# Causal attention with a latent key/value: pairing the diagonal key tiles of a query group into shared steps

### Which function is being tuned?

```python
xn = layernorm(x)
# attention, 16 heads of 64, of which 32 columns take part
q = rms_norm((xn @ Wq) per head)                  # 64 per head, the first 32 are used
kv = xn @ Wkv                                     # 128 latent columns
k = rms_norm((kv @ Wk) per head);  v = (kv @ Wv) per head      # 32 each
scores = einsum('bhtr,bhsr->bhts', q[..., :32], k) / 8
probs = softmax(where(s > t, -inf, scores))
att = pad(einsum('bhts,bhsd->bhtd', probs, v)) @ Wo
# linear layer on operands rounded to a 6-bit grid, in blocks of 32 with a scale
ffn = dequant(mx_quantize(xn)) @ dequant(mx_quantize(weight)).T + bias
return x + att + ffn
```

### What was edited?

- The seven narrow diagonal steps of a quad become four: key tiles 8g+i and 8g+8-i (i = 1 to 3), whose needed columns are 512-64i and 64i, share the 512 columns of the banks and of the probability buffer; tile 8g+4 stays alone with 256 columns. One exponential and one mask instruction serve a pair; the score products, value products and VectorE adds stay one set per tile. There are 272 steps instead of 320.
- The semaphores of score products, value products and denominators count once per set of four heads, with the last one, instead of once per head.
- ScalarE checks the buffers' semaphores first and that of the scores last; VectorE checks its accumulator's semaphore before that of the probabilities.
- VectorE copies a quad's rows out of PSUM in the second step of the next quad instead of at the end of its own, and does the four reciprocals two per step, in the third and fourth step, instead of one per step in steps 2 to 5.

```diff
--- before.py
+++ after.py
@@ -209,18 +209,32 @@
         RBANK = (3, 4, 7)
 
 
-        steps = [(g, qd, kt) for g in range(4) for qd in range(4) for kt in range(8 * g + 8)]
+
+
+        def parts_of(g):
+            full = [[(kt, 0, 0, 512)] for kt in range(8 * g + 1)]
+            pairs = [[(8 * g + i, 64 * i, 64 * i, 512 - 64 * i), (8 * g + 8 - i, 0, 512 - 64 * i, 64 * i)]
+                     for i in range(1, 4)]
+            return full + pairs + [[(8 * g + 4, 256, 256, 256)]]
+
+        steps = [(g, qd, parts) for g in range(4) for qd in range(4) for parts in parts_of(g)]
         NS = len(steps)
-        first_col = lambda g, kt: 64 * max(0, kt - 8 * g)
-        diag_before = np.cumsum([0] + [int(kt >= 8 * g) for g, _, kt in steps]).tolist()
+        is_diag = lambda s: steps[s][2][0][0] >= 8 * steps[s][0]
+        quad_no = lambda s: 4 * steps[s][0] + steps[s][1]
+
+        low = lambda s: 256 if len(steps[s][2]) == 1 and steps[s][2][0][3] == 256 else 0
+        diag_before = np.cumsum([0] + [int(is_diag(s)) for s in range(NS)]).tolist()
+        adds_before = np.cumsum([0] + [len(st[2]) for st in steps]).tolist()
         chunk_of, chunks = [], []
-        for s, (g, qd, kt) in enumerate(steps):
+        for s, (g, qd, parts) in enumerate(steps):
+            kt = parts[0][0]
             if kt % 8 == 0:
                 chunks.append((qd, kt // 8, s))
             chunk_of.append(len(chunks) - 1)
-        quad_first = [s for s, (g, qd, kt) in enumerate(steps) if kt == 0]
-        quad_last = [s for s, (g, qd, kt) in enumerate(steps) if kt == 8 * g + 7]
-        quad_no = lambda s: 4 * steps[s][0] + steps[s][1]
+        quad_first = [s for s in range(NS) if s == 0 or quad_no(s) != quad_no(s - 1)]
+        quad_last = [s - 1 for s in quad_first[1:]] + [NS - 1]
+
+        den_at = [next(s for s in range(quad_first[q] + 2, NS) if True) for q in range(1, 16)]
 
         row_tiles = [12, 13, 0, 1, 2, 3, 4, 5, 6, 7, 14, 15, 8, 9, 10, 11]
         units = [(rt, hf, rt >= 12) for rt in row_tiles for hf in range(2)]
@@ -230,14 +244,14 @@
         goal = [32, 32 + 72, 32 + 72 + 120, FILL]
         fill_to = []
         for g in range(4):
-            ws = [512 - first_col(g, kt) for gg_, _, kt in steps if gg_ == g]
+            ws = [sum(p[3] for p in st[2]) for st in steps if st[0] == g]
             base = goal[g - 1] if g else 0
             acc_w = np.cumsum(ws) / sum(ws)
             fill_to += [int(base + round(a * (goal[g] - base))) for a in acc_w]
 
         for g in range(1, 4):
             cap = unit_start[2 * row_tiles.index(4 * (g - 1))] + 8
-            for s in range(quad_first[4 * g], quad_first[4 * g] + 8):
+            for s in range(quad_first[4 * g], den_at[4 * g - 1] + 4):
                 fill_to[s] = min(fill_to[s], cap)
         unit_at = [next(s for s in range(NS) if fill_to[s] >= unit_start[u + 1]) for u in range(32)]
         tile_at = [next(s for s in range(NS) if fill_to[s] > unit_start[2 * i]) for i in range(16)]
@@ -294,7 +308,7 @@
                 elif n == 2:
                     e.wait_ge(p_q, 32)
                 else:
-                    e.wait_ge(p_av, 4 * (chunks[n - 2][2]))
+                    e.wait_ge(p_av, adds_before[chunks[n - 2][2]])
                 e.wait_ge(st_k[0], 32 * (c + 1))
                 e.wait_ge(st_k[1], 32 * (c + 1))
                 e.wait_ge(st_v[0], 128 * (c + 1))
@@ -388,12 +402,14 @@
             e.wait_ge(ld_fb, 16)
             add_bias(0)
             add_bias(1)
-            for s, (g, qd, kt) in enumerate(steps):
-                if kt >= 8 * g:
-                    c0 = first_col(g, kt)
+            for s, (g, qd, parts) in enumerate(steps):
+                if is_diag(s):
+
                     e.wait_ge(a_e, s + 1)
-                    pm = ap(o_p + 2048 * (s % 3) + c0, [[512, 4], [1, 64]])
-                    e.tensor_tensor(pm, pm, ap(o_cst + 128, [[0, 4], [1, 64]]), OP.mult).then_inc(g_m, 1)
+                    blocks = [[parts[0][1], len(parts)], [1, 64]]
+                    pm = ap(o_p + 2048 * (s % 3) + parts[-1][1], [[512, 4]] + blocks)
+                    mask = ap(o_cst + 128, [[0, 4], [0, len(parts)], [1, 64]])
+                    e.tensor_tensor(pm, pm, mask, OP.mult).then_inc(g_m, 1)
                 for i in range(2, 16):
                     if tile_at[i] == s:
                         add_bias(i)
@@ -473,26 +489,28 @@
 
 
             def probs_v(s):
-                g, qd, kt = steps[s]
-                c0 = first_col(g, kt)
+                g, qd, parts = steps[s]
                 qn_ = quad_no(s)
-                if kt == 0 and qn_ >= 2:
+                if s == quad_first[qn_] and qn_ >= 2:
                     e.wait_ge(v_rec, 4 * (qn_ - 1))
-                if kt >= 8 * g:
+                if is_diag(s):
                     e.wait_ge(g_m, diag_before[s + 1])
-                for h in range(4):
-                    off = o_ring + 2048 * (chunk_of[s] % 3) + 1024 + 128 * (kt % 8) + 32 * h
-                    mm(bank(4 + qn_ % 2, c0, 512 - c0, 32 * h, 32), tl(off, 32),
-                       tl(o_p + 2048 * (s % 3) + 512 * h + c0, 512 - c0),
-                       kt == 0, kt == 8 * g + 7, tp=(0, 32 * h), skipg=True).then_inc(p_av, 1)
+                for kt, pc, oc, w in parts:
+                    for h in range(4):
+                        off = o_ring + 2048 * (chunk_of[s] % 3) + 1024 + 128 * (kt % 8) + 32 * h
+                        m = mm(bank(4 + qn_ % 2, oc, w, 32 * h, 32), tl(off, 32),
+                               tl(o_p + 2048 * (s % 3) + 512 * h + pc, w),
+                               kt == 0, s == quad_last[qn_], tp=(0, 32 * h), skipg=True)
+                    m.then_inc(p_av, 1)
 
             def denominators(qn_):
                 e.wait_ge(v_cp, qn_ + 1)
-                e.wait_ge(v_acc, quad_last[qn_] + 1)
+                e.wait_ge(v_acc, adds_before[quad_last[qn_] + 1])
                 acc = o_acc1 if qn_ % 2 else o_acc0
                 for h in range(4):
-                    mm(bank(4 + qn_ % 2, 0, 512, 32 * h, 32), ones32, tl(acc + 512 * h, 512),
-                       True, True, tp=(0, 32 * h), skipg=True).then_inc(p_den, 1)
+                    m = mm(bank(4 + qn_ % 2, 0, 512, 32 * h, 32), ones32, tl(acc + 512 * h, 512),
+                           True, True, tp=(0, 32 * h), skipg=True)
+                m.then_inc(p_den, 1)
 
             def out_mm(rt, hf, qd, b, start, stop):
                 at = tl(o_at + 2048 * (rt // 4 % 2) + 512 * qd + 128 * (rt % 4), 128)
@@ -522,21 +540,22 @@
 
             e.wait_ge(a_t, n_r)
             filled = 0
-            for s, (g, qd, kt) in enumerate(steps):
-                c0 = first_col(g, kt)
+            for s, (g, qd, parts) in enumerate(steps):
                 n = chunk_of[s]
-                if kt % 8 == 0:
+                if parts[0][0] % 8 == 0:
                     e.wait_ge(ld_kv[n % 3], 32 * (n // 3 + 1))
                 e.wait_ge(a_e, s)
-                for h in range(4):
-                    mm(bank(h, c0, 512 - c0),
-                       tl(o_ring + 2048 * (n % 3) + 128 * (kt % 8), 128, 32 * h, 32),
-                       tl(o_q + 2048 * qd + 512 * g + c0, 512 - c0, 32 * h, 32),
-                       True, True, tp=(32 * h, 0)).then_inc(p_s, 1)
+                for kt, pc, oc, w in parts:
+                    for h in range(4):
+                        m = mm(bank(h, pc, w),
+                               tl(o_ring + 2048 * (n % 3) + 128 * (kt % 8), 128, 32 * h, 32),
+                               tl(o_q + 2048 * qd + 512 * g + oc, w, 32 * h, 32),
+                               True, True, tp=(32 * h, 0), skipg=True)
+                m.then_inc(p_s, 1)
                 if s:
                     probs_v(s - 1)
-                if kt == 2 and s > 2:
-                    denominators(quad_no(s) - 1)
+                if s in den_at:
+                    denominators(den_at.index(s))
                 for f in range(filled, fill_to[s]):
                     fill(f)
                 filled = fill_to[s]
@@ -664,7 +683,7 @@
 
             def reciprocal_part(qn_, j):
                 if j == 0:
-                    e.wait_ge(p_den, 4 * (qn_ + 1))
+                    e.wait_ge(p_den, qn_ + 1)
                 e.reciprocal(tl(o_rd + 128 * j, 128), bank(4 + qn_ % 2, 128 * j, 128)).then_inc(v_rec, 1)
 
             def attention_rows(qn_):
@@ -681,28 +700,38 @@
             e.wait_ge(st_v[1], 16 * 32)
             e.wait_ge(st_k[0], 16 * 8)
             e.wait_ge(st_k[1], 16 * 8)
+            def copy_rows(qn_):
+                e.wait_ge(p_av, adds_before[quad_last[qn_] + 1])
+                e.wait_ge(v_at, qn_)
+                e.tensor_copy(tl(o_av, 512), bank(4 + qn_ % 2)).then_inc(v_cp, 1)
+
             k_out = 0
-            for s, (g, qd, kt) in enumerate(steps):
-                c0, w = first_col(g, kt), 512 - first_col(g, kt)
+            for s, (g, qd, parts) in enumerate(steps):
                 qn_ = quad_no(s)
```

(59 more changed lines are left out.)

### What does the profiler show before the change?

How to read it: one execution, slowest core, us unless ns; L and a number is a source line. 1 busy time by engine, 2 the same in 40 slices (tenths; PEclk the granted TensorE clock), 3 DMA queues, 4 the chain that set the end, 5 groups by cost and what they waited for, 6 DMA issues and landing times.

```text
span 1588.6 us, 21161 instructions; the slowest of 8 cores (1565.8 to 1588.6 us)
## 1 busy us (share of the span) xinstructions
PE 1453.5 (91%) x7216; PEld 507.6 (32%) x7216; DVE 1093.6 (69%) x1093; ACT 657.2 (41%) x605; POOL 200.9 (13%) x244
## 2 busy tenths in 40 slices
PE   5899899999997998998999999999999998998988
PEld 2444444444442332222222222222222222222223
DVE  2787877878784567667676767676776766767662
ACT  1133333333232334444545454544455555555540
POOL 0011111111112221112011101010201102001010
PEclk8999888889887889999999999999999999999998
DMA  9253643545336223222222231331321313131101
GB/s 304 61 172 91 182 146 86 166 145 173 93 91 214 55 53 77 70 60 61 60 60 60 67 76 45 68 86 38 82 70 38 80 40 80 34 84 37 39 9 53
DMA packets 38456, 139.35 MB, mean 88 GB/s; under 512 B 4944, under 2 KB 5072, under 8 KB 36176
## 3 DMA queue, kind: packets, MB, share of 16 engines
q1 hardware_dynamic: 30672, 112.83, 25.9%
q0 software_dynamic: 7680, 25.17, 5.0%
HBM read 104.43 MB, written 33.55 MB: 87 GB/s over the span
## 4 chain that ended last, share of the span: by engine, by line
PE 67%; ACT 18%; DVE 6%; issue 5%; POOL 1%; DMA 1%; SPq 1%; ACTq 1%; DVEq 0%; POOLq 0%
PE psB L404 38%; PE psA L404 27%; ACT arena L804 17%; PE psB L441 1%; POOL arena L396 1%; DMA arena<-x 1%; PE psA L441 1%; DVE arena L566 1%; DVE arena L604 1%; DVE arena L595 1%; DVE arena L606 1%; DVE arena L602 1%; DVE arena L587 1%; SPq L277 0%; DVE arena L623 0%
## 5 line engine op out<-in xcount | busy, mean ns | idle before, releaser
L404 PE MATMUL psB<-arena 128*32 128x512 f32 (+8 forms) x4000 | 974.5, 575 | 18.4 <-POOL arena L396 11.7
L701 DVE TENSOR_TENSOR arena<-arena 128x2048 f32<-128x2048 f32 (+7 forms) x304 | 603.9, 1986 | 321.1 <-ACT arena L804 191.0
L804 ACT ACTIVATE arena<-psA 128x2048 f32<-128x2048 f32 (+3 forms) x320 | 506.3, 1582 | 540.5 <-PE psA L404 501.2
L404 PE MATMUL psA<-arena 32*128 32x512 f32 (+9 forms) x2832 | 466.2, 583 | 81.5 <-ACT arena L804 65.0
L404 PEld LDWEIGHTS psB<-arena 128*32 128x32 f32 (+1 forms) x4000 | 294.5, 138 | 641.1 <-issue 638.4
L404 PEld LDWEIGHTS psA<-arena 32*128 32x128 f32 (+1 forms) x2832 | 164.8, 190 | 379.3 <-issue 379.3
L396 POOL TENSOR_TENSOR arena<-arena 128x256 f32<-128x256 f32 x128 | 101.2, 790 | 909.0 <-ACT arena L804 908.9
L367 POOL DMA_DIRECT2D v_d<-arena x64 | 40.1, 631 | 258.1 <-ACT arena L784 258.1
L623 DVE TENSOR_REDUCE arena<-arena 128x16 f32<-128x512 f32 x32 | 21.9, 685 | 66.8 <-ACT arena L765 66.8
L772 ACT ACTIVATE arena<-arena 128x25 f32<-128x25 f32 x34 | 7.6, 224 | 144.4 <-DVE arena L637 121.5
L668 DVE RECIPROCAL arena<-psB 128x128 f32<-128x128 f32 x64 | 60.6, 950 | 2.4 <-PE psB L404 2.4
(11 more groups left out here) (47 smaller groups left out, 431.8 us busy)
## 6 DMA issues: line engine op xcount, KB each, us to landing
arena<-x SPq DMA_DIRECT2D x48, 512.0 KB, 6.6
arena<-khat_d SPq DMA_DIRECT2D x40, 512.0 KB, 5.8
arena<-v_d SPq DMA_DIRECT2D x40, 512.0 KB, 7.1
arena<-xt SPq DMA_DIRECT2D x16, 1024.0 KB, 10.7
v_d<-arena POOLq DMA_DIRECT2D x64, 128.0 KB, 3.3
khat_d<-arena POOLq DMA_DIRECT2D x16, 512.0 KB, 3.4
xd_d<-arena POOLq DMA_DIRECT2D x16, 512.0 KB, 8.3
arena<-xd_d SPq DMA_DIRECT2D x16, 512.0 KB, 5.6
```

The costliest lines, as they stand in the source:

```text
L404: return e.matmul(out, lhsT, rhs, start=start, stop=stop, tile_position=tp, skip_group_check=skipg)
L701: e.tensor_tensor(acc, acc, pr, OP.add).then_inc(v_acc, 1)
L804: e.activation(ap(o_p + 2048 * (s % 3) + c0, [[512, 4], [1, w]]), bank3(0, [[512, 4], [1, w]], c0), AF.Exp).then_inc(a_e, 1)
```

### What were the times without the change?

| | before |
|---|---|
| median of runs | 1579.58 us |
| profiled execution, its time | 1590.18 us |
| its span, slowest core (2) | 1588.6 us |
| spans of the eight cores | 1565.8 to 1588.6 us |
| TensorE busy / VectorE / ScalarE / GpSimd | 1453.5 / 1093.6 / 657.2 / 200.9 us |
| chain that ended last, by engine | PE 67%, ACT 18%, DVE 6%, issue 5% |

### Did it help?

The kernel now needs 3.1% less time.

The kernel after took 1535.56 us (median of 4 runs), the kernel before 1579.24 us (4 runs), a gain of about 44 us. The ratio is 0.9692, 95% interval 0.9608 to 0.9777, or 35 to 62 us; it includes one run of the kernel before at 1599.92 us, and the two medians alone give 0.972. The profiled execution took 1532.4 us and its slowest core spans 1530.8 us, with a mean granted clock of TensorE of 0.943, the same as that of the core shown before. Medians are over all runs of a kernel, also those in which one die of the chip had a clearly lower granted clock than the other; ratios leave such runs out, and for the pairing alone, further down, which has no others, the numbers of the other die are given beside the medians.

A forecast was written before the change was run, and what follows sets the result against it. In attention TensorE was taken to wait for the exponential to empty the only four score banks. Narrow steps (8 and 17 us) and wait order (13) sum to 38 us: 1541 us, range 1522 to 1566.

The forecast's parts named there:

- the order of the waits: Attention steps waiting on the exponential: with the releasing wait last, ScalarE starts some 0.08 us sooner, 13 us in all.
- the signals: Semaphores of the products in the attention stage: signalling once per set of four heads was counted as nothing.
- the narrow steps: Diagonal steps: less waiting gains about 2 us in each of the last four quads, 1.4 in twelve earlier: 8 plus 17.
- count of steps: Full attention steps: 51.8 us of TensorE idle before scores, at 0.26 each, taken as about 170 waiting steps.
- price of 0.22 us for each second set of products: Three pairs of a late diagonal: about 0.22 us each for scores and for value products, adding 1.3 us.
- 0.9 us for mask waits: Late diagonal: waits on a mask twice as large add 0.9 us, by doubling 0.79 us.
- the term for the twelve others: Narrow steps of the twelve earlier quads, with more fillers and less idle: 1.4 us each, 17 in all.
- The feared slowdown: GpSimd masks and bunched VectorE work hold 48 pair steps and neighbours 1 to 1.5 us longer; near 1600 us; chance 0.04.

### Why the forecast came out right in sum and wrong in its parts

**Outcome.** The forecast was 1541 us, range 1522 to 1566; measured were 1535.56 us, a gain of 44 us against 38 forecast. The direction and the range held, the sum in part by luck: the order of the waits (13 us forecast) was worth 20, the signals (nothing forecast) 13, the narrow steps (25 forecast) 31 to 36, and a cost of about 13 us was missing.

**Main cause.** The outcome is made of two gains of about 32 and 31 us and a loss of about 13. The first gain is that of a shorter loop in the full steps. (A quad is one query group of 512 rows times four heads; its steps take one tile of 128 keys each. A filler is a product of the linear layer or the output projection between steps.) TensorE cannot write the next scores until ScalarE has read the last ones, since there is one set of score banks. In steps with one filler product this loop, not TensorE's work, set the pace, and TensorE idled 0.26 us in each. The change lets the exponential start 0.17 us sooner after the scores: the loop went from 3.45 to 3.28 us. With only the order of ScalarE's waits and the single signals changed, and the narrow steps left as they were, the kernel took 1548.73 us against 1580.25, 32 us less by the ratio 0.9796. The second is that of the narrow steps: with the pairing added to these two edits, and VectorE's copy left at the end of the quad, it took 1517.42 us, measured side by side, 31 us less again. The loss is that of the moved copy, below. From the first exponential to the end of the span the median core took 1076.1 us in the kernel before, 1046.1 with the two edits, 1015.7 with the pairing as well, and 1028.8 in the kernel after, which also moves the copy.

**The order of the waits** (forecast: 0.08 us a step, 13 us in all). The mechanism was right, the size too small: changed alone it took the step from 3.45 to 3.34 us and the kernel to 1559.9 us, 20 us. Two waits that had long been met still cost about 0.055 us each when they stood behind the one that releases. The forecast took 0.08 us out of the 0.29 us between scores and exponential; the trace of before has these waits as records, 0.055 us apart, between the scores' signal and the exponential, and I had not read them. Its count of steps was off as well: the 51.8 us of idle at 0.26 us make 199 steps, not 170. The trace of before counts 157 waits of TensorE for the exponential behind 600 us.

**The single signals** ("I count as nothing"). This step failed. Alone they brought the exponential 0.06 us nearer to the scores and the kernel to 1567.98 us against 1580.25, 13 us less by the ratio 0.9919. The Trainium skill, page "TensorE: Matmul & The Clock Gate", section "The cost: per-tile semaphore tail", says that increments of side-by-side products serialize and gives 26.3 ns for each. By that rule three fewer would save 79 ns, an estimate; the traces agree in direction and show 0.06 us (1.43 to 1.37 us from scores to exponential).

**The narrow steps** (forecast: 2 us in each of the last four quads, 1.4 in the twelve others, 25 in all). The mechanism was right, and so was the size in the late quads; the term for the twelve others was too small. With the pairing, and the copy, the order of the waits and the signals as before, the diagonal of a late quad took 13.94 us against 16.19, where 14.3 was forecast. The forecast's price of 0.22 us for each second set of products was wrong: the eight score products of a pair span 1.15 to 1.20 us, four of full width 1.14, and the value products with one filler 2.13 against 2.12. Its 0.9 us for mask waits was a little low: 0.26, 0.27 and 0.70 us. In that kernel query groups 0, 1 and 2 became 11, 9.7 and 7.5 us shorter, which is 2.8, 2.4 and 1.9 us a quad in place of 1.4; group 3 became 10.3 us shorter up to its last exponential, but 3 to 4 us came back behind it, which leaves some 1.7 a quad where 2 was forecast. Why the earliest quads gain most is not shown. That kernel also kept the reciprocals two per step, VectorE's order of waits and a shorter cap on the fillers at the start of a query group; no run tells these from the pairing. The whole kernel gained 35 to 36 us (1560.58 us against 1596.96; median core of the die at the higher clock 1530.9 against 1566.1).

**The moved copy** (forecast: not mentioned). This step is missing from the forecast, and it is where gain was given back. In the kernel after, VectorE copies a quad's rows behind a 2.29 us add of the next quad's second step, and TensorE waits 14.7 us in all for it ahead of the denominators. With the copy put back to the end of its quad, and all else as changed, the kernel took 1517.42 us in place of 1535.56. Of these 18 us some 3 lie in the first stage, which the copy does not touch; from the first exponential on it is 1028.8 against 1015.7 us, so the moved copy costs about 13 us. With pairing and moved copy together, but the old order of waits and a signal per head, the kernel took 1570.14 us against 1584.41, so the pairing's package as made is worth about 14 us (7 to 20), and 17 to 18 us from the first exponential on.

**The feared slowdown** (doubled masks, bunched adds and reciprocals, near 1600 us) did not come. TensorE's wait for masks grew from 11.7 to 16.2 us in all, and the two reciprocals in one step (1.76 us) ran while TensorE worked.

### What carries over to other kernels?

Where one buffer set is handed back and forth, the pace is a loop of latencies: read it as start to start, and put the wait that comes last at the end of the list, so that the others are passed before it arrives. Signal once per set of products that run side by side. When a copy or eviction is moved, look at what is queued ahead of it on its engine and at who needs it: here a move that looked harmless cost about 13 us, over a third of what the pairing gained.

### What did the runs show of the hardware that was not expected?

- A wait of ScalarE that is already met costs 0.055 us. In the trace of before the wait for the scores is recorded at 1300.097 us, the two others follow at 1300.152 and 1300.207, and the exponential starts at 1300.27. In the kernel after the two others are recorded during the exponential of the step before (1311.447 and 1311.502 us), and only the wait for the scores, at 1314.644, stands ahead of the exponential at 1314.71.
- Three signals fewer per set of four products brought the exponential 0.06 us nearer.
- A second set of four narrow products behind a first one, 512 columns in all, added 0.01 to 0.06 us to the 1.14 us of four full-width ones.
- VectorE's adds lengthen beside GpSimd's masks. In the diagonal the 512-element add took 1.64 us in the kernel after where the same add of the kernel before took 0.69, and the 1024-element add, beside a 3.07 us GpSimd add, 3.12 us where 1.23 is its length without overlap. It is the later of the two that waits, whichever engine it is on. Timeline of the kernel after:

```profile
1284.39 1.27 POOL L412 TENSOR_TENSOR arena<-arena 128x512 f32<-128x512 f32 x1 [2.20 <-ACT arena L830]
...
1284.57 1.64 DVE L726 TENSOR_TENSOR arena<-arena 128x512 f32<-128x512 f32 x1 [0.17 <-DVE arena L726]
...
1286.38 1.49 DVE L726 TENSOR_TENSOR arena<-arena 128x1280 f32<-128x1280 f32 x1 [0.17 <-DVE arena L726]
1286.40 2.06 POOL L412 TENSOR_TENSOR arena<-arena 128x256 f32<-128x256 f32 x1 [0.74 <-ACT arena L830]
...
1288.42 3.07 POOL L400 TENSOR_TENSOR arena<-arena 128x1024 f32<-128x1024 f32 x1
...
1289.45 3.12 DVE L726 TENSOR_TENSOR arena<-arena 128x1024 f32<-128x1024 f32 x1 [0.17 <-DVE arena L726]
```

The Trainium skill, page "SBUF — State Buffer", section "Who interferes with whom", has contention only at the port pair that the two engines share, and there as an exclusive lock. The trace agrees. The mask that started at 1284.39 us kept its 1.27 us, its length without overlap, and ended at 1285.66; the add that started 0.18 us later ended 0.55 us behind it, where alone it takes 0.69. Two microseconds later the roles are exchanged: the add kept its 1.49 us, and the mask of 256 elements ended 0.59 us behind it, 2.06 us in all, where alone it takes 0.73. So the later one waits for the whole of the earlier one and then needs some 0.14 us less than alone; in the kernel after, all six 512-element adds that started during a GpSimd instruction ended 0.55 us behind it.
